# A two-layer mixture-of-experts kernel: weighted expert rows on ScalarE, an earlier end of the experts, marks and running sums in other pieces

## The diff under test

- ScalarE, not VectorE, weights the two halves of an expert's rows on their way out of PSUM; the factor 0.5 moves to the copy of the weights.
- The experts are dealt out over the tiles up to the end of the last pair's first loop; the sum of the experts is added to `acc` in pieces of two tiles in the last pair's second loop.
- In the second loop ScalarE copies OUT, signals it free, copies the state, and squares from the copy in SBUF.
- Layer 2: VectorE makes a tile's block marks by one comparison, and GpSimd multiplies them by the token's number. The four scans become 16 pieces, one in each of the first steps of the block loop; the steps of the mixer's division follow later; buffers are laid out anew, with six in place of eight for gathered rows.

```diff
-FIRST_EXPERT_PAIR, LAST_EXPERT_TILE = 1, 12
+FIRST_EXPERT_PAIR, LAST_EXPERT_TILE = 1, 8
-RX = 8
+RX = 6
# GpSimd, layer 2
-            pool.wait_ge(s_qms, 1)
-            g.tensor_tensor(pw[:], ss[:], neg_half[:], ALU.pow).then_inc(s_qpw, 1)
+            for c in range(TT):
+                if c == 5:
+                    pool.wait_ge(s_qms, 1)
+                    g.tensor_tensor(pw[:], ss[:], neg_half[:], ALU.pow).then_inc(s_qpw, 1)
+                pool.wait_ge(s_hot, c + 1)
+                g.tensor_tensor(block_hot[c % 2], block_hot[c % 2],
+                                token_f[:, c:c + 1].unsqueeze(2).broadcast_to([P, TOP1, BLOCKS]), ALU.mult).then_inc(s_number, 1)
# TensorE, layer 2
                 pe.wait_ge(s_hot, c + 1)
+                pe.wait_ge(s_number, c + 1)
# ScalarE
+            def expert_y(n):
+                act.wait_ge(s_ys, n + 2)
+                if n >= RING:
+                    act.wait_ge(s_yst[n % RING], n // RING * 32)
+                act.wait_ge(s_keep, n + 1)
+                for h in range(2):
+                    last = A(y_sb[0:HC, n % RING, h, :], YB[0:HC, h * D:(h + 1) * D], ACT.Copy,
+                             scale=slot_w[0:HC, n % 4, h:h + 1])
+                last.then_inc(s_ye, 1)
...
                         if 1 <= i <= E0:
                             silu_s(i - 1)
+                    for i in pair.steps(s, 1):
+                        if i >= 2:
+                            expert_y(i - 2)
...
-                    copy(o_sb[:, c, :], OUT[:, 0:D])
-
-                    A(ok[:, c, :], OUT[:, 0:P], ACT.Square, accum_out=ss[:, 2 * c:2 * c + 1])
-                    A(th_rows[:, c, :], OUT[:, P:2 * P], ACT.Square,
-                      accum_out=ss[:, 2 * c + 1:2 * c + 2]).then_inc(s_oA, 1)
+                    copy(o_sb[:, c, :], OUT[:, 0:D]).then_inc(s_oA, 1)
                     if c < TT - 1:
                         state(7 + c, sv_sb[:], ST[:, 0:D])
+                    act.wait_ge(s_oA, pair.at(TT, c + 1))
+                    A(ok[:, c, :], o_sb[:, c, 0:P], ACT.Square, accum_out=ss[:, 2 * c:2 * c + 1])
+                    A(th_rows[:, c, :], o_sb[:, c, P:2 * P], ACT.Square,
+                      accum_out=ss[:, 2 * c + 1:2 * c + 2]).then_inc(s_sq, 1)
...
-            act.wait_ge(s_yc, 2)
             for s in range(-2, BLOCKS):
# VectorE
-            def expert_y(n):
...
-                    last = V.tensor_scalar(y_sb[0:HC, n % RING, h, :], YB[0:HC, h * D:(h + 1) * D],
-                                           slot_w[0:HC, n % 4, h:h + 1], 0.5, ALU.mult, ALU.mult)
-                last.then_inc(s_ye, 1)
...
+                    elif c >= 4:
+                        two = slice(2 * (c - 4), 2 * (c - 4) + 2)
+                        if c == 4:
+                            dve.wait_ge(s_moe, 16)
+                            dve.wait_ge(s_gD, pair.taken(pair.use("wo", 3))[1])
+                        V.tensor_tensor(acc[:, two, :], acc[:, two, :], moe[:, two, :], ALU.add).then_inc(s_added, 1)
...
-                    dve.wait_ge(s_moe, 16)
-                    dve.wait_ge(s_gD, pair.taken(pair.use("wo", 3))[1])
-                    link(V.tensor_tensor(acc[:], acc[:], moe, ALU.add))
...
-                for k in range(TOP1):
-                    last = V.tensor_scalar(block_hot[c % 2][:, k, :], upto128[:, 0:BLOCKS], block_at[:, c, k:k + 1],
-                                           token_f[:, c:c + 1], ALU.is_equal, ALU.mult)
-                last.then_inc(s_hot, 1)
+                V.tensor_tensor(block_hot[c % 2], upto128[:, 0:BLOCKS].unsqueeze(1).broadcast_to([P, TOP1, BLOCKS]),
+                                wide(block_at[:, c, 0:TOP1], BLOCKS), ALU.is_equal).then_inc(s_hot, 1)
...
-            for k in range(KD):
-                dve.wait_ge(s_t3e, 8)
-                V.tensor_tensor_scan(wcum[:, k * T:(k + 1) * T], ones[:], wcT[:, k, :], 0.0, ALU.mult, ALU.add)
-            for k in range(KD):
-                dve.wait_ge(s_t3e, 12)
-                V.tensor_tensor_scan(kvcum[:, k * T:(k + 1) * T], ones[:], kvT[:, k, :], 0.0, ALU.mult, ALU.add
-                                     ).then_inc(s_yc, 1)
+            def cumulate(step):
+                src, dst = ((wcT, wcum), (kvT, kvcum))[step // 8]
+                k, part = step // 4 % 2, step % 4
+                n = T // 4
+                dve.wait_ge(s_t3e, 8 + 4 * (step // 8))
+                first = 0.0 if part == 0 else dst[:, k * T + part * n - 1:k * T + part * n]
+                link(V.tensor_tensor_scan(dst[:, k * T + part * n:k * T + (part + 1) * n], ones[:, 0:n],
+                                          src[:, k, part * n:(part + 1) * n], first, ALU.mult, ALU.add))
...
-                if 2 <= s < 42:
-                    y_step((s - 2) // 5, (s - 2) % 5)
+                if s < 15:
+                    cumulate(s + 1)
+                elif s < 55:
+                    y_step((s - 15) // 5, (s - 15) % 5)
```

More of the change, by code:

```diff
@@ L282, in build @@
         bxT = wv[:, 0:2 * D].rearrange("p (a k t) -> p a k t", a=2, k=KD)
[L283 to L286, removed]
+        bsil = wv[:, 2 * D:2 * D + 2 * F1].rearrange("p (a f) -> p a f", a=2)
+        bh = wv[:, 2 * D + 2 * F1:2 * D + 4 * F1].rearrange("p (a f) -> p a f", a=2)
+        bhT = wv[:, 2 * D + 4 * F1:2 * D + 4 * F1 + 2 * P].rearrange("p (a t) -> p a t", a=2)
+        by = [wv[:, 5 * D + r * D:6 * D + r * D] for r in range(RY - 2)] + [xn[:, r, :] for r in range(RX, TT)]
         names = """s_x s_c s_pool s_dve s_var s_rstd s_xn s_xT s_xTe s_lg s_sh s_ex s_comb s_gw s_wqks s_wvg s_wo s_wos
-            s_gfull s_gD s_gA s_e s_eb s_rT s_sc s_mask s_out s_okD s_oA s_st s_stc s_sub s_pv s_th s_ms s_pw s_on
-            s_att s_chosen s_rank s_slot s_xnd s_zero s_rowhot s_colhot s_list0 s_colid s_idx s_flag s_flagi s_prob s_probd s_keep s_moe
+            s_gfull s_gD s_gA s_e s_eb s_rT s_sc s_mask s_out s_okD s_oA s_sq s_st s_stc s_sub s_pv s_th s_ms s_pw s_on
+            s_att s_chosen s_rank s_slot s_xnd s_zero s_rowhot s_colhot s_list0 s_colid s_idx s_flag s_flagi s_prob s_probd s_keep s_moe s_added
             s_T s_Te s_gus s_sl s_hs s_ys s_ye s_w8
@@ L292, in build @@
             s_yc s_eid s_eidr s_eoff s_wres s_bT s_bxT s_bgu s_bsl s_bh s_bhT s_bhTc s_by s_byc s_w1 s_yadd
-            s_du s_ds s_dh s_dd s_dhi s_dlo s_tot s_yh s_yl s_xn1 s_hot s_list s_row s_yd""".split()
+            s_du s_ds s_dh s_dd s_dhi s_dlo s_tot s_yh s_yl s_xn1 s_hot s_number s_list s_row s_yd""".split()
         (s_x, s_c, s_pool, s_dve, s_var, s_rstd, s_xn, s_xT, s_xTe, s_lg, s_sh, s_ex, s_comb, s_gw, s_wqks, s_wvg, s_wo,
-         s_wos, s_gfull, s_gD, s_gA, s_e, s_eb, s_rT, s_sc, s_mask, s_out, s_okD, s_oA, s_st, s_stc, s_sub, s_pv, s_th,
+         s_wos, s_gfull, s_gD, s_gA, s_e, s_eb, s_rT, s_sc, s_mask, s_out, s_okD, s_oA, s_sq, s_st, s_stc, s_sub, s_pv, s_th,
          s_ms, s_pw, s_on, s_att, s_chosen, s_rank, s_slot, s_xnd, s_zero, s_rowhot, s_colhot, s_list0, s_colid, s_idx,
-         s_flag, s_flagi, s_prob, s_probd, s_keep, s_moe, s_T, s_Te, s_gus, s_sl, s_hs, s_ys, s_ye, s_w8,
+         s_flag, s_flagi, s_prob, s_probd, s_keep, s_moe, s_added, s_T, s_Te, s_gus, s_sl, s_hs, s_ys, s_ye, s_w8,
          s_qkv, s_qkve, s_qms, s_qpw, s_thw, s_wvv, s_t3, s_t3e, s_rqk, s_done, s_gates, s_tick, s_wh, s_wl, s_xh, s_xl,
          s_yc, s_eid, s_eidr, s_eoff, s_wres, s_bT, s_bxT, s_bgu, s_bsl, s_bh, s_bhT, s_bhTc, s_by, s_byc, s_w1, s_yadd,
-         s_du, s_ds, s_dh, s_dd, s_dhi, s_dlo, s_tot, s_yh, s_yl, s_xn1, s_hot, s_list, s_row, s_yd) = map(sem, names)
+         s_du, s_ds, s_dh, s_dd, s_dhi, s_dlo, s_tot, s_yh, s_yl, s_xn1, s_hot, s_number, s_list, s_row, s_yd) = map(sem, names)
         s_we = [sem(f"s_we{i}") for i in range(RING)]
@@ L410, in block_store @@
                 sp.wait_ge(s_byc, n + 1)
-                sp.dma_start(y_rows1[n * P:(n + 1) * P, :], by[:, n % RY, :]).then_inc(s_bst[n % RY], 16)
+                sp.dma_start(y_rows1[n * P:(n + 1) * P, :], by[n % RY]).then_inc(s_bst[n % RY], 16)
             sp.wait_ge(s_xn, 2 * TT)
@@ L1440, in keep_weights @@
                 dve.wait_ge(s_T, n + 1)
-                V.tensor_copy(slot_w[0:HC, n % 4, :].unsqueeze(2), xg[0:HC, n % RING, :, D + n:D + n + 1]).then_inc(s_keep, 1)
-            def expert_y(n):
[L1444 to L1448, removed]
-                    last = V.tensor_scalar(y_sb[0:HC, n % RING, h, :], YB[0:HC, h * D:(h + 1) * D],
-                                           slot_w[0:HC, n % 4, h:h + 1], 0.5, ALU.mult, ALU.mult)
-                last.then_inc(s_ye, 1)
+                V.tensor_scalar(slot_w[0:HC, n % 4, :].unsqueeze(2), xg[0:HC, n % RING, :, D + n:D + n + 1], 0.5, None, ALU.mult
+                                ).then_inc(s_keep, 1)
             def gate_and_add(pair, ot, wo_name):
@@ L1463, in gate_and_add @@
                     dve.wait_ge(s_gfull, pair.full(n))
+                    if wo_name == "wo_end":
+                        dve.wait_ge(s_added, i + 1)
```

(7 more changed lines are left out.)

## The program it belongs to

```python
x = L0_attn_hidden_states                     # 1 x 1024 x 256
xn = _layernorm(x)
x = x + _L0_attn_ref(xn, ...) + _L0_ffn_ref(xn, ...)
xn = _layernorm(x)
x = x + _L1_attn_ref(xn, ...) + _L1_ffn_ref(xn, ...)

# _L0_attn_ref: 16 heads, two gated recurrences over the tokens with 64 slots each,
#   o = o * rsqrt(mean(o*o) + EPS) * g_norm_weight;  o = o * (g * sigmoid(g));  o @ Wo
# _L0_ffn_ref: 64 experts of width 128, each token goes to 8:
#   h = silu(x @ w13_e[:128].T) * (x @ w13_e[128:].T);  out += combine[:, e] * (h @ w2_e.T)
# _L1_attn_ref:
#   w = exp(k);  kv_cum = cumsum(w * v);  w_cum = cumsum(w)
#   y = sigmoid(q) * (kv_cum / (w_cum + 1e-06));  x + (u * silu(g)) @ w_out.T, with u, g from y
# _L1_ffn_ref: 32 experts of width 96, each token goes to 6, and a shared expert
```

## The kernel as it stood

| what | us |
| --- | --- |
| median of three runs | 1082.2 (1080.67 to 1082.43) |
| the profiled execution's own time | 1081.75 |
| its span | 1080.0 |
| PE busy | 940.4 (87%) |
| DVE busy | 667.7 (62%) |
| POOL busy | 545.1 (50%) |
| ACT busy | 390.9 (36%) |

### One profiled run, no edit

The page is one execution under the profiler, slowest core; times in us unless marked ns, Lnnn a source line. Parts: engine busy times, 40 slices in busy tenths (PEclk is TensorE's granted clock), DMA queues, the critical chain, the costliest instruction groups (busy, mean ns, idle before and its releaser), DMA issues.

```text
span 1080.0 us, 16653 instructions
## 1 busy us (share of the span) xinstructions
PE 940.4 (87%) x5540; PEld 808.0 (75%) x5540; DVE 667.7 (62%) x1452; ACT 390.9 (36%) x1135; POOL 545.1 (50%) x452
## 2 busy tenths in 40 slices
PE   3878898998998899899999889989558599999997
PEld 3666796887787689788778778877447588886786
DVE  4866656556654665665755366563477778555697
ACT  2323632532442153244324223422136655553221
POOL 4100380686378268647825863762221666653760
PEclk9978999999998999999999899999858699999999
DMA  5300130662264165336416442631284256694441
GB/s 187 111 1 11 31 88 10 165 141 50 66 178 93 20 140 147 61 73 165 99 28 158 103 87 55 146 64 16 50 322 161 70 170 186 183 137 132 132 127 40
DMA packets 63925, 113.48 MB, mean 105 GB/s; under 512 B 10592, under 2 KB 38752, under 8 KB 63712
## 3 DMA queue, kind: packets, MB, share of 16 engines
q0 software_dynamic: 26624, 45.11, 22.3%
q1 hardware_dynamic: 37216, 67.27, 18.7%
HBM read 84.38 MB, written 27.97 MB: 104 GB/s over the span
## 4 chain that ended last, share of the span: by engine, by line
PE 61%; DVE 19%; issue 6%; DMA 5%; POOL 5%; ACT 3%; DVEq 0%; POOLq 0%; SPq 0%
PE bank L626 14%; PE bank L680 6%; PE bank L713 5%; PE bank L1018 4%; PE bank L688 4%; PE bank L734 3%; PE bank L875 3%; PE bank L1031 3%; DMA y_sum<-y_sb,idx 3%; POOL y_sum L510 2%; DVE pbd L1538 2%; PE bank L777 2%; PE bank L850 2%; PE bank L780 2%; PE bank L1008 2%
## 5 line engine op out<-in xcount | busy, mean ns | idle before, releaser
L510 POOL DMA_INDIRECT y_sum<-y_sb,idx x128 | 191.0, 1492 | 146.8 <-DVE y_sb L1449 74.4
L500 POOL DMA_INDIRECT room<-xn_rows,idx x128 | 126.5, 988 | 142.2 <-issue 108.5
L574 POOL DMA_INDIRECT xn<-xn_rows,row_of x80 | 85.8, 1072 | 42.9 <-PE bank L1008 31.6
L680 PE MATMUL bank<-xgT,room 128*128 128x192 f32 x512 | 96.6, 333 | 0.0
L1486 DVE TENSOR_TENSOR masked<-bank,causal 128x256 f32<-128x256 f32 x128 | 53.6, 420 | 55.0 <-PE bank L734 54.6
L680 PEld LDWEIGHTS bank<-xgT,room 128*128 128x128 f32 x512 | 86.3, 195 | 1.4
L1434 DVE SCALAR_TENSOR_TENSOR sil_s<-sil_s,bank 128x192 f32<-128x192 f32 x64 | 22.7, 354 | 101.1 <-ACT sil_s L1107 74.1
L1018 PE MATMUL bank<-wres,room 128*128 x320 | 67.3, 334 | 5.5 <-ACT room L1265 5.5
L688 PE MATMUL bank<-room,hT_s 128*96 128x256 f32 x256 | 67.4, 386 | 3.1 <-DVE y_sb L1449 3.0
L1167 ACT ACTIVATE th<-bank 128x512 f32<-128x512 f32 x32 | 19.1, 598 | 139.6 <-PE bank L626 139.6
L1449 DVE TENSOR_SCALAR y_sb<-bank,slot_w 96x256 f32<-96x256 f32 x128 | 55.5, 473 | 21.2 <-PE bank L688 20.9
(11 more groups left out here) (294 smaller groups left out, 2475.3 us busy)
## 6 DMA issues: line engine op xcount, KB each, us to landing
room<-in_w SPq DMA_DIRECT2D x64, 384.0 KB, 3.4
wres<-in_w SPq DMA_DIRECT2D x4, 2560.0 KB, 20.3
y_rows<-room SPq DMA_DIRECT2D x80, 128.0 KB, 2.5
wvg_sb<-in_wvg SPq DMA_DIRECT2D x8, 512.0 KB, 6.1
wqks_sb<-in_wqks SPq DMA_DIRECT2D x8, 384.0 KB, 4.7
wst<-in_wsw SPq DMA_DIRECT2D x8, 384.0 KB, 3.1
xn_rows<-xn SPq DMA_DIRECT2D x2, 1024.0 KB, 11.8
wo_raw<-in_wo SPq DMA_DIRECT2D x8, 256.0 KB
```

The source lines that it names most:

```text
L500: g.indirect_dma_start(xg[0:HC, n % RING, h, :], None, xn_rows, bass.IndirectOffsetOnAxis(ap=idx[0:HC, 2 * n + h:2 * n + h + 1], axis=0)). ...
L510: g.indirect_dma_start(y_sum, bass.IndirectOffsetOnAxis(ap=idx[0:HC, 2 * n + h:2 * n + h + 1], axis=0), y_sb[0:HC, n % RING, h, :], None, ...
L574: g.indirect_dma_start(bx[:, n % RX, :], None, xn_rows1, bass.IndirectOffsetOnAxis(ap=row_of[:, n:n + 1], axis=0)).then_inc(s_bx[n % RX], 16)
L680: last = mm(GU[:, gu * CAP:(gu + 1) * CAP], wex[:, n % RING, w:w + P], xgT[:, n % 2, k, :], start=k == 0, stop=k == KD - 1)
```

## Expected

It took TensorE to limit layer 1's expert loops and nearly everything in layer 2 to lie on the chain. Savings 1.8 + 3 - 2 + 2.5 + 8.8 - 1 = 13 us gave 1069 us, range 1061 to 1077.

## Timing with the edit

The kernel now needs 0.69% more time.

The changed kernel took 1087.61 us (median), the kernel before 1079.58 us in the same series: 1.0069 times as long, 95% interval 1.0050 to 1.0087. The forecast of 1069 us, faster, was wrong. The profiled execution took 1090.19 us, a little above the median; that of before took 1081.75 us.

The account below looks back on a forecast made before the run.

Parts of the forecast that it names:

- the expert work that leaves this loop fills earlier tiles and may cost 2 us there: Last pair's second loop, layer 1: experts dealt to earlier tiles may cost 2 us in those tiles.
- The weighting on ScalarE, counted as zero: Layer 1 expert loops, TensorE-limited: two VectorE operations of 473 ns become two ScalarE ones of about the same length; zero.
- The strongest rival named: ScalarE's queue delays token and state copies 0.3 us in each of 64 experts: 19 us back, 1088 us; slower 0.05.
- 1.8 us for the addition: Behind the last pair: the 2.29 us addition before normalising moves into the loop, 1.8 us off.
- 3 us for the loop: Last pair's second loop: ScalarE frees OUT after the copy, before the squares, so TensorE waits about 3 us less.
- The marks, 2.5 us off: Layer 2: marks cost 1.39 us per token tile, one comparison about 0.6; 2.5 us off in all, not 6.
- the cycle of two buffers: Layer 2 marks: GpSimd's multiplication enters this cycle, so the gain was taken as 2.5 us, not 6.
- The scans, 8.8 us off less 1 given back: Before layer 2's first block: scans in pieces run beside blocks, 8.8 off; pieces and fewer gather buffers may return 1 us.

## Afterwards

### Why the prediction was wrong

**Main cause.** The kernel became slower because dealing the experts to an earlier end made GpSimd late for TensorE. The number of the end tile, changed alone in the old kernel from 12 to 8, cost 17.9 us (1099.46 against 1081.53). Undone in the changed kernel, with the sum of the experts added at the end again, it gave 13.0 us back (1074.63 against 1087.61). The way it costs is shown by moving the split of the weights into high and low parts from GpSimd to VectorE: TensorE's waits for the low part `wqks_lo` vanish, and the kernel takes 1074.33 us with the early end kept.

**The step that failed: "the expert work that leaves this loop fills earlier tiles and may cost 2 us there".** The loop is the last pair's second one. The 2 us had no row behind them, and the step named no wait for GpSimd, through whose queue all expert work passes. Between the profiled executions with the experts ending at tile 12 and at tile 8, all else but the addition alike, the last pair's first loop ended 16.7 us later (729.91 against 713.24). GpSimd issues two gathers of about 1.0 us and two additions of about 1.5 us for every expert, each with 0.3 us between them, in order with the splits and powers that each pair needs. The trace before showed what this would meet: TensorE already waited three times for gathered tokens, up to 3.8 us. Both new waits, of 4.9 and 4.1 us, also brought the clock down from 2.4 to 1.2 GHz: behind the one at 346.5 us it was granted at 0.50 in the next 5 us, behind the one at 540.2 us at 0.66 on the mean. The two stretches with these waits, from one first loop's end to the next, took 102.3 and 103.6 us, against 95.9 and 96.7 with the split on VectorE and the same experts in them. The Trainium skill, "TensorE: Matmul & The Clock Gate", section "HAM oscillation — how this bites in real kernels", tells of such waits for data after which TensorE starts at half its clock; the trace agrees, with 1.05 us for two products behind the wait and 0.63 us later. Why the waits fall just where they do stays open: the early end adds only 4% of expert work to a tile on the mean.

**The weighting on ScalarE, counted as zero: mis-sized.** It takes 464 ns an operation there against 473 on VectorE, as reckoned, but put back on VectorE it cost 6.5 us. The strongest rival named, ScalarE's queue holding up token and state copies, is refuted by this; that the kernel's 1087.61 us meets the 1088 us which the rival gave is chance. In which wait the gain lies isn't shown.

**The end of the last pair, 1.8 us for the addition and 3 us for the loop: right in size.** From the end of its first loop to the last normalising it took 51.3 us instead of 55.9, so 4.5 us were gained. The normalising now starts 0.2 us behind the end of GpSimd's power instead of 2.0, which is the addition's share of 1.8; the loop up to the start of that power is 2.8 us shorter. For the loop the forecast named only ScalarE's new order: that order, with the weighting on ScalarE and the late end kept, gave 2.3 us, and the early end alone in the old kernel 1.9, so the two don't add up and their shares aren't separated.

**The marks, 2.5 us off: wrong in direction.** With the old marks the changed kernel took 3.6 us less. The forecast priced the comparison rightly (0.65 us for an estimate of 0.6) and named the cycle of two buffers, but not that the two engines slow each other there: the block comparison went from 0.65 to 1.44 us on VectorE, the multiplication from 0.99 to 1.63 on GpSimd. Besides, GpSimd's power, which the next stage waits for, now stands behind the multiplication of an earlier tile (it starts 4.4 us after its input is ready; before it was 0.1). The Trainium skill, "SBUF — State Buffer", section "Who interferes with whom", says that a VectorE instruction with two inputs in SBUF contends with a GpSimd instruction that reads SBUF. These operations are of that kind, and the longer times agree. It isn't so beside every GpSimd operation: beside its power of 3.31 us the same comparison took 0.65 us. The six old operations had GpSimd nearly free beside them.

**The scans, 8.8 us off less 1 given back: right in kind, too large.** From the end of ScalarE's last copy before the blocks to the first block's product the gap fell from 7.5 us to 2.2, so 5.3 us. The forecast counted the scans in full, but they had begun 1.9 us before that copy ended, and now ScalarE waits 1.7 us for the first gathered rows. The blocks and dense units behind took 1.4 us longer. With the old marks kept the first block came 5.0 us nearer to the last normalising; as the new marks cost part of this, only 2.7 us reach it in the changed kernel.

### What to carry to other kernels

Before work is dealt out anew, even a little more tightly, look at every in-order queue that serves it, not only at the busiest engine. A service engine that is busy for half the span (GpSimd, 51% here) can be late at single points, and there its short jobs for the critical engine (here a split of 2 us) stand behind its long series. Such jobs belong on an engine with slack: moving the split was worth 13.3 us here, about what undoing the new deal gave. A wait of TensorE is to be priced with the clock that follows it, and an operation split over VectorE and GpSimd with the times the two have when they run side by side.

### What the runs showed of the hardware that was not expected

- A VectorE comparison of 128x480 took 0.65 us alone and 1.44 us beside a GpSimd multiplication, and that 0.99 us alone and 1.63 us beside a VectorE comparison of 128x768. Overlapped, the three took 2.31 us (839.82 to 842.13); in turn, by their times alone, they would take some 2.6 us, so little is saved.
- Beside GpSimd's power of 128x16, which took 3.31 us, the same VectorE comparison took 0.65 us, as alone.
- The split of 128x768 took 2.3 us on GpSimd in the stretch that TensorE waited for, 1.81 us in the kernel before, and 0.95 us on VectorE.
- The cost of an earlier end of the experts comes at once and doesn't grow further: 1081.53 us with tile 12, 1101.85 with tile 10, 1099.46 with tile 8, the last two within each other's scatter.
